# Reordering TensorE's queue around two sets of transposes, and moving a rounding from ScalarE to VectorE, in a one-core language-model tower

## The chip, the cores and the metric

The kernel runs on one core of a Trainium2 chip. A core has a matrix engine (TensorE, PE in the profile), a vector engine (VectorE, DVE), an activation engine (ScalarE, ACT), GpSimd (POOL) and a queue engine (SyncE, SP). Each works through its own list of instructions in order, and waits on semaphores that the others raise. The metric is the device time of one execution in microseconds; less is better.

## The reference, cut to what matters

4096 tokens (4 x 1024) go through an embedding made of three sine layers, then a gated block, then a feed-forward block. D is 256.

```python
# embedding: 16 bits of the id -> three sine layers of 64 -> 256
h = tok(ids)
# gated block on layernorm(h) = x
xn = rmsnorm(x) * w_mix
g, v, d = xn @ Wg.T + bg, xn @ Wv.T + bv, xn @ Wd.T + bd
x = x + scan(sigmoid(g) * tanh(v), 0.001 + 0.998 * sigmoid(d))    # h[t] = a[t]*h[t-1] + s[t]
xn = rmsnorm(x) * w_ffn
x = x + (silu(xn @ W_gate.T) * (xn @ W_up.T)) @ W_out.T           # 768 wide
h = h + x
# feed-forward block on layernorm(h)
u = round_to_1_256(layernorm(h) @ w1 + b1)                        # 1024 wide
y = interp(u, 33 points of exact gelu on [-4, 4])                 # 0 below, u above
y = round_to_1_256(y)
h = h + round_to_1_256(y @ w2 + b2)
```

## The kernel before

The tokens are cut into 8 chunks of 512 (NCH = 8), and a chunk into four row tiles of 128. The work is a software pipeline of three stages that every engine runs through together. Iteration i does stage 0 on chunk i (embedding, norms, the gvd products, the scan, the residual x2), stage 1 on chunk i - 1 (gate and up products, their product with W_out, the third norm, the product with w1), and stage 2 on chunk i - 2 (the gelu's interpolation and the down product with w2). `active(first, s)` says whether stage s has a chunk in this iteration. Iterations 0 and 1 fill the pipeline, 2 to 7 have all three stages, 8 and 9 drain it.

All order is written out by hand. In iterations 2 to 7 TensorE's list is: the embedding (L453); six gate and up pairs (`gate_up`, L499, 12 matmuls each, 72 in all) into the four PSUM banks `mmb[0..3]` in turn, with the W_out products (L515) set between and behind them into `rowb`; six folded gvd products (L486, L487); `down` for row tiles 0 and 1 (L526, 16 matmuls of 256 columns each); eight transposes of the third norm's rows `xn` into `trb` (L492, semaphore t4_mm, called t4 here); `down` for tile 2; a wait for t4_hi and t4_lo; eight transposes of the scan's result, also into `trb` (L627, t2_mm, called t2); eight w1 products b = 0..7 (L499, six matmuls each), with `down` for tile 3 behind b = 1 and the transposes of the second norm's rows (t3, L492) behind b = 6. A `down` half uses bank 2 (tiles 0, 1) or bank 3 (tiles 2, 3), and the product b = 3 takes bank 3 again once `final` has read it (y_rdy).

A column block is split for exactness into a rounded part, which ScalarE copies out of `trb` (`hi_parts`, t4_hi), and a rest, which VectorE subtracts (`lo_parts`, t4_lo, L909).

VectorE, in each gate and up step f, does the two products that make `sw` (L993, L998), and behind them the pieces of the gelu that `LATE` lists: `slopes` (L915, L917, L920) and `values` (L927). For a chunk, q = 0..3 counts pairs of blocks, so `slopes` and `values` are run four times on 128 x 1024. q = 0 and the slopes of q = 1 are done at the end of one iteration, the rest in the next. Behind step 5 come the scaled sines and their rests (L971, L976, L977, semaphore xs_lo, which TensorE's gvd products wait for), `values` of q = 3, then the sum h3 (L1014), its statistics (L948, L953), the third norm (L983), which needs GpSimd's rstd (L405), the scan (L1041, twice), `lo_parts`, `final` of half 0, the residual x2 (L1059), `final` of half 1, and the second norm (L1068).

`values` writes an int32 (256 times the value, rounded by the conversion), and ScalarE turns it back into a float in `ffn` (`ffn_values`, L699), which raises ffn_rdy; `down` waits for all four. ScalarE's own list in the gate and up steps is a tanh per step (L756), the embedding's rows (L744), and what `GRID` lists: `segments` (L684), `grid_values` (two gelus, L692 and L693) and `ffn_values`. Behind the transposes it runs `hi_parts`, the numerators (L802), the squares for the second norm (L806, with `trb` as a place to write), and more of the gelu.

In the last two iterations the gelu of chunk 7 is finished without any gate and up work beside it, and `last_down` takes its blocks as each ffn_rdy comes.

Of the kernel before, what the change touches and what calls it, by code (L numbers as in the profile page):

```python
# [27 lines left out]
P = 128  # L28
# [9 lines left out]
QUANT = 256.0  # L38
SEG = 64
LN_EPS, RMS_EPS = 1e-5, 1e-6  # L40
RA = 4
RG = 2
# [7 lines left out]
GRID = ((0, 2), (2, 0)), ((2, 1),), ((3, 0), (1, 2), (3, 1)), (), ((2, 2),), (), ()  # L50


def tower(nc, ids, ids_rows, w_sine, w_emb, impulse, vectors, w_gvd, w_gu, w_out, f_w1, f_w2, f_b2,
# [12 lines left out]
    with ExitStack() as ctx:  # L66
# [361 lines left out]
        def _(pe):  # L428
# [117 lines left out]
            def body(i, first, pair_):  # L546
# [49 lines left out]
                if first == NCH + 1:  # L596
                    last_down(i)
                elif active(first, 2):
                    wait(pe, ffn_rdy, i - 2, FP)
                    down(i, first, 0)  # L600
                    down(i, first, 1)
                    if first == NCH:
                        down(i, first, 2)
# [6 lines left out]
                if first == NCH:  # L610
                    down(i, first, 3)
                elif active(first, 2) and first < NCH:
                    down(i, first, 2)
                if first == 1:
                    keep_warm(rowb[1], WARM[3], sines3[:, 0])
                if active(first, 1):
# [5 lines left out]
                if active(first, 0):  # L622
                    wait(pe, scan_rdy, i, KD)
                    for half in range(2):
                        for t in (2 * half, 2 * half + 1):
                            for k in range(KD):
                                mm = pe.transpose(trb[half][:, (t % 2 * KD + k) * P:(t % 2 * KD + k + 1) * P],  # L627
                                                  gate_t[:, k, t * P:(t + 1) * P], ident[:])
                        mm.then_inc(t2_mm[0], 1)
                if first == 0:  # L630
                    keep_warm(rowb[1], WARM[4], sines3[:, 0])
                for b in range(FF):
# [4 lines left out]
                    if b == 1 and active(first, 2) and first < NCH:  # L637
                        down(i, first, 3)
# [8 lines left out]
        def _(act):  # L647
# [47 lines left out]

            def ffn_values(c, q):

                wait(act, interp_rdy, c, q + 1)
                nc.scalar.activation(ffn[:, 2 * q:2 * q + 2].rearrange("p b n -> p (b n)"),  # L699
                                     grid[:, q % RG, 0].bitcast(I32), ACT.Copy, scale=1.0 / QUANT).then_inc(ffn_rdy[0], 1)  # L700
# [30 lines left out]
            def body(i, first, pair_):  # L731
# [15 lines left out]
                if active(first, 1):  # L747
# [3 lines left out]
                    for f in range(FS + 1):  # L751
# [11 lines left out]
                        if active(first, 2):  # L763
                            for q, step in GRID[f]:
                                (segments, grid_values, ffn_values)[step](i - 2, q)
# [362 lines left out]
```

## Time and profile before

| | |
|---|---|
| median of 3 runs | 516.71 us (514.36 to 516.78) |
| the profiled execution | 516.68 us, of which the span of its instructions is 514.9 |
| TensorE busy | 473.0 us, 92% of the span |
| VectorE busy | 385.6 us, 75% |
| ScalarE busy | 311.7 us, 61% |
| GpSimd busy | 121.0 us, 23% |
| DMA | 20 GB/s over the span |

Times are measured from the span's start. A busy matrix engine is not one at its peak: its matmuls are pipelined, so that the listed duration of one (0.28 us for 256 columns, 0.39 for 512) is longer than the step from one start to the next. On the other engines also a listed duration overlaps the next instruction's start a little.

### The profile page before, as it was taken

What the parts mean: (1) busy time and instruction counts of PE and PEld (TensorE: products, weight loads), DVE (VectorE), ACT (ScalarE), POOL (GpSimd) and SP (SyncE); (2) the same over time, 40 slices, a digit from 0 to 9 for tenths busy, and PEclk for the clock granted to TensorE, in tenths of its full rate; (3) what the DMA queues carried; (4) which work ended last, traced back from release to release, by engine and by line L of the source; (5) the groups of instructions that cost most, each with busy time, mean ns of one, the idle gap of its engine ahead of it and who ended that gap; (6) DMA issues with size and microseconds to landing.
All of it is one profiled execution on the core that took longest, in us unless ns stands there. A gap on an engine that the chain in (4) does not pass through costs nothing.

```text
span 514.9 us, 6922 instructions
## 1 busy us (share of the span) xinstructions
PE 473.0 (92%) x2308; PEld 387.9 (75%) x2308; DVE 385.6 (75%) x627; ACT 311.7 (61%) x480; POOL 121.0 (23%) x151
## 2 busy tenths in 40 slices
PE   7856899699989999999989998999899999999965
PEld 4324578478888888788878888888788888789755
DVE  5777655659896798679777988688867976785585
ACT  3779313399338944687448843893478545961592
POOL 1042630222422052206111412214220621100000
PEclk9986999999999999999999999999999999999977
DMA  8600000000001000100001000100010000000101
GB/s 240 220 1 0 1 0 1 0 2 1 0 2 42 0 2 0 43 0 0 0 0 41 0 0 0 41 0 0 0 41 0 0 0 22 18 1 1 42 0 41
DMA packets 7859, 10.34 MB, mean 20 GB/s; under 512 B 735, under 2 KB 6946, under 8 KB 7842
## 3 DMA queue, kind: packets, MB, share of 16 engines
q1 hardware_dynamic: 7842, 10.12, 6.0%
q8 instruction: 9, 0.15, 0.1%
q14 instruction: 8, 0.07, 0.0%
HBM read 5.93 MB, written 4.19 MB: 20 GB/s over the span
## 4 chain that ended last, share of the span: by engine, by line
PE 68%; DVE 14%; ACT 9%; issue 5%; POOL 3%; DMA 1%; POOLq 0%; DVEq 0%; SPq 0%; ACTq 0%
PE bank L499 37%; PE bank L515 16%; PE bank L526 5%; PE bank L492 3%; DVE st L948 2%; POOL rstd L405 2%; PE bank L448 2%; DVE arena L983 2%; PE bank L453 2%; ACT arena L802 2%; PE bank L627 1%; DVE wf_lo L903 1%; DVE arena L1014 1%; DVE arena L943 1%; DVE bank L937 1%
## 5 line engine op out<-in xcount | busy, mean ns | idle before, releaser
L515 PE MATMUL bank<-wout,sw 128*128 128x256 f32 x384 | 85.5, 379 | 0.0
L499 PE MATMUL bank<-xt_a_hi,wgu_hi 128*128 128x512 f32 x192 | 77.7, 405 | 2.6 <-DVE arena L993 1.3
L515 PEld LDWEIGHTS bank<-wout,sw 128*128 128x128 f32 x384 | 72.3, 190 | 9.8
L499 PE MATMUL bank<-xt_a_lo,wgu_hi 128*128 128x512 f32 x192 | 74.8, 390 | 0.0
L499 PE MATMUL bank<-xt_a_hi,wgu_lo 128*128 128x512 f32 x192 | 74.8, 390 | 0.0
L917 DVE TENSOR_TENSOR arena<-arena 128x1024 f32<-128x1024 f32 x32 | 44.0, 1374 | 29.8 <-ACT arena L693 29.8
L802 ACT ACTIVATE arena<-bank,vecs 128x512 int16<-128x512 f32 x64 | 42.6, 679 | 38.7 <-PE bank L499 38.7
L526 PE MATMUL bank<-wf_hi,ffn 128*128 128x256 f32 x224 | 54.4, 283 | 0.0
L756 ACT ACTIVATE arena<-bank 128x512 f32<-128x512 f32 x48 | 28.9, 601 | 41.2 <-PE bank L499 39.3
L526 PE MATMUL bank<-wf_lo,ffn 128*128 128x256 f32 x224 | 53.6, 279 | 0.0
L499 PE MATMUL bank<-xt_b_hi,wf_hi 128*128 128x512 f32 x128 | 52.5, 410 | 0.7
L499 PE MATMUL bank<-xt_b_hi,wf_lo 128*128 128x512 f32 x128 | 50.6, 395 | 0.0
L499 PE MATMUL bank<-xt_b_lo,wf_hi 128*128 128x512 f32 x128 | 50.6, 395 | 0.0
L699 ACT ACTIVATE ffn<-arena 128x1024 fp32r<-128x1024 int32 x32 | 34.0, 1061 | 21.2 <-DVE arena L927 21.2
L499 PEld LDWEIGHTS bank<-xt_a_hi,wgu_hi 128*128 128x128 f32 x192 | 36.1, 188 | 11.5 <-DVE arena L993 2.0
L526 PEld LDWEIGHTS bank<-wf_hi,ffn 128*128 128x128 f32 x224 | 42.0, 188 | 0.6
L526 PEld LDWEIGHTS bank<-wf_lo,ffn 128*128 128x128 f32 x224 | 42.0, 188 | 0.4
L499 PEld LDWEIGHTS bank<-xt_a_lo,wgu_hi 128*128 128x128 f32 x192 | 36.0, 188 | 7.7
L499 PEld LDWEIGHTS bank<-xt_a_hi,wgu_lo 128*128 128x128 f32 x192 | 36.1, 188 | 7.3
L920 DVE SCALAR_TENSOR_TENSOR arena<-arena 128x1024 f32<-128x1024 f32 x32 | 39.5, 1234 | 1.1
L927 DVE SCALAR_TENSOR_TENSOR arena<-arena 128x1024 int32<-128x1024 f32 x32 | 39.5, 1233 | 0.6
L993 DVE SCALAR_TENSOR_TENSOR arena<-arena,bank 128x512 f32<-128x512 f32 x48 | 32.7, 681 | 8.3 <-ACT arena L756 7.8
(122 smaller groups left out, 905.6 us busy)
## 6 DMA issues: line engine op xcount, KB each, us to landing
out<-arena SPq DMA_DIRECT2D x7, 512.0 KB, 3.0
arena<-f_w SPq DMA_DIRECT2D x2, 1024.0 KB, 12.9
arena<-w_gu SPq DMA_DIRECT2D x1, 1536.0 KB, 8.2
arena<-w_gvd SPq DMA_DIRECT2D x1, 768.0 KB, 4.8
arena<-w_out SPq DMA_DIRECT2D x1, 768.0 KB, 9.9
out<-arena SPq DMA_DIRECT2D x2, 256.0 KB, 2.2
arena<-ids SPq DMA_DIRECT2D x2, 128.0 KB, 3.4
arena<-w_sine SPq DMA_DIRECT2D x1, 192.0 KB, 3.6
```

The costliest lines, as they stand in the source:

```text
L405: nc.gpsimd.tensor_tensor(rstd3[:], pin3[:], expo[:, 0:NT], ALU.pow).then_inc(ln3_rdy[0], 1)
L492: mm = pe.transpose(trb[k][:, t * P:(t + 1) * P], src[:, t, k * P:(k + 1) * P], ident[:])
L499: mm = pe.matmul(dst, lhs, rhs, start=n == 0, stop=n == len(terms) - 1)
L515: mm = pe.matmul(dst, sw[:, a, rows_], wout[0][:, f, :], start=f == 0 and t % 2 == 0, stop=f == FS - 1 and t % 2 == 1, skip_group_check=True)
L526: mm = pe.matmul(mmb[use % 4][:, t % 2 * D:(t % 2 + 1) * D], ffn[:, b, t * P:(t + 1) * P], wf2[e][:, b, :], start=b == 0 and e == 0, stop= ...
L699: nc.scalar.activation(ffn[:, 2 * q:2 * q + 2].rearrange("p b n -> p (b n)"), grid[:, q % RG, 0].bitcast(I32), ACT.Copy, scale=1.0 / QUANT ...
L756: nc.scalar.activation(th[:, f % 2], mmb[(GU0 + 2 * f) % 4][:], ACT.Tanh, scale=0.5).then_inc(th_rdy[0], 1)
L802: nc.scalar.activation(num[:, b], src, ACT.Identity, bias=f1_b[:, b:b + 1]).then_inc(num_rdy[0], 1)
L917: V.tensor_tensor(g[:, 1], g[:, 1], g[:, 0], ALU.subtract).then_inc(diff_rdy[0], 1)
L920: V.scalar_tensor_tensor(out=g[:, 1], in0=g[:, 1], scalar=QUANT / SEG, in1=num2[:, q], op0=ALU.mult, op1=ALU.mult).then_inc(prod_rdy[0], 1)
L927: V.scalar_tensor_tensor(out=g[:, 0].bitcast(I32), in0=g[:, 0], scalar=QUANT, in1=g[:, 1], op0=ALU.mult, op1=ALU.add).then_inc(interp_rdy[ ...
L993: V.scalar_tensor_tensor(out=th[:, f % 2], in0=th[:, f % 2], scalar=1.0, in1=gate, op0=ALU.add, op1=ALU.mult).then_inc(sg_rdy[0], 1)
```

## The change

Four things change together.

1. TensorE's list in iterations with all stages: `down` of tiles 0, 1 and 2 now stands ahead of both sets of transposes; t4 and t2 follow one another; then comes `down` of tile 3; then the wait for t4_hi and t4_lo; then the eight w1 products with nothing between them but t3.
2. t2 is written to `rowb` in place of `trb`, so it need not wait until `trb` has been emptied. x2 reads from `rowb`, and ScalarE's squares use `rowb` as their place to write and stand ahead of the first numerator.
3. The rounding of the gelu: `slopes` no longer scales by 256, `values` writes a float, and a new VectorE instruction adds and subtracts a large constant (STEP), which rounds to multiples of 1/256, and writes `ffn`. ScalarE's `ffn_values` is gone, and `GRID` is packed tighter: both gelu pieces of q = 2 in step 0, segments of q = 3 in step 1, gelus of q = 3 in step 2.
4. VectorE does both halves of x2 first and then both halves of `final`.

```diff
@@
+STEP = ROUND / QUANT
@@
-GRID = ((0, 2), (2, 0)), ((2, 1),), ((3, 0), (1, 2), (3, 1)), (), ((2, 2),), (), ()
+GRID = ((2, 0), (2, 1)), ((3, 0),), ((3, 1),), (), (), (), ()
@@ TensorE
                 elif active(first, 2):
                     wait(pe, ffn_rdy, i - 2, FP)
-                    down(i, first, 0)
-                    down(i, first, 1)
-                    if first == NCH:
-                        down(i, first, 2)
+                    for t in range(NT - 1):
+                        down(i, first, t)
...
                 if active(first, 1):
                     wait(pe, xn3_rdy, i - 1, 1)
                     to_columns(xn, t4_mm)
-                if first == NCH:
-                    down(i, first, 3)
-                elif active(first, 2) and first < NCH:
-                    down(i, first, 2)
                 if first == 1:
                     keep_warm(rowb[1], WARM[3], sines3[:, 0])
+                if active(first, 0):
+                    wait(pe, scan_rdy, i, KD)
+                    for half in range(2):
+                        for t in (2 * half, 2 * half + 1):
+                            for k in range(KD):
+                                mm = pe.transpose(rowb[half][:, (t % 2 * KD + k) * P:(t % 2 * KD + k + 1) * P],
+                                                  gate_t[:, k, t * P:(t + 1) * P], ident[:])
+                        mm.then_inc(t2_mm[0], 1)
+                if first == 0:
+                    keep_warm(trb[1], WARM[4], sines3[:, 0])
+                if active(first, 2) and first <= NCH:
+                    down(i, first, 3)
                 if active(first, 1):
                     wait(pe, t4_hi, i - 1, KD)
                     wait(pe, t4_lo, i - 1, KD)
...
-                if active(first, 0):
-                    wait(pe, scan_rdy, i, KD)
...
-                if first == 0:
-                    keep_warm(rowb[1], WARM[4], sines3[:, 0])
                 for b in range(FF):
...
-                    if b == 1 and active(first, 2) and first < NCH:
-                        down(i, first, 3)
@@ ScalarE
-            def ffn_values(c, q):
-
-                wait(act, interp_rdy, c, q + 1)
-                nc.scalar.activation(ffn[:, 2 * q:2 * q + 2].rearrange("p b n -> p (b n)"),
-                                     grid[:, q % RG, 0].bitcast(I32), ACT.Copy, scale=1.0 / QUANT).then_inc(ffn_rdy[0], 1)
...
-                if active(first, 2) and first <= NCH:
-                    ffn_values(i - 2, FP - 1)
...
+                if active(first, 0):
+                    wait(act, x2_rdy, i, 2)
+                    for t in range(NT):
+                        ins = nc.scalar.activation(rowb[t // 2][:, t % 2 * D:(t % 2 + 1) * D], x2[:, t], ACT.Square,
+                                                   accum_out=ss[:, t:t + 1])
+                    ins.then_inc(sq_rdy[0], 1)
                 for b in range(FF):
...
-                    if first == NCH:
-                        ffn_values(i - 1, 1)
-                        grid_values(i - 1, FP - 1)
-                        for q in range(2, FP):
-                            ffn_values(i - 1, q)
-                    else:
-                        grid_values(i - 1, 1)
+                    grid_values(i - 1, FP - 1 if first == NCH else 1)
@@ VectorE
-                V.scalar_tensor_tensor(out=g[:, 1], in0=g[:, 1], scalar=QUANT / SEG, in1=num2[:, q], op0=ALU.mult,
-                                       op1=ALU.mult).then_inc(prod_rdy[0], 1)
+                V.tensor_tensor(g[:, 1], g[:, 1], num2[:, q], ALU.mult).then_inc(prod_rdy[0], 1)
...
-                V.scalar_tensor_tensor(out=g[:, 0].bitcast(I32), in0=g[:, 0], scalar=QUANT, in1=g[:, 1], op0=ALU.mult,
+                V.scalar_tensor_tensor(out=g[:, 0], in0=g[:, 1], scalar=1.0 / SEG, in1=g[:, 0], op0=ALU.mult,
                                        op1=ALU.add).then_inc(interp_rdy[0], 1)
+                wait(dve, interp_rdy, c, q + 1)
+                V.tensor_scalar(ffn[:, 2 * q:2 * q + 2].rearrange("p b n -> p (b n)"), g[:, 0], STEP, STEP, ALU.add,
+                                ALU.subtract).then_inc(ffn_rdy[0], 1)
...
-                if active(first, 2):
-                    final(i - 2, parity, 0, down_bank[0])
...
-                        V.scalar_tensor_tensor(out=flat(x2), in0=trb[half][:], scalar=0.5, in1=flat(x), op0=ALU.mult,
+                        V.scalar_tensor_tensor(out=flat(x2), in0=rowb[half][:], scalar=0.5, in1=flat(x), op0=ALU.mult,
...
                 if active(first, 2):
-                    final(i - 2, parity, 1, down_bank[1])
+                    for half in range(2):
+                        final(i - 2, parity, half, down_bank[half])
```

## Rows read from the trace of the kernel before

**Rows 1.** By stretch: us, busy PE, PEld, DVE, ACT, POOL, granted clock, DMA.
```profile
169.55:224.72 55.17, 53.71 (x281) 45.89 (x281) 44.18 (x71) 35.03 (x56) 14.68 (x17) 1.00 0.03 10
```

**Rows 2.** Timeline of TensorE, one iteration: start us, us, what, idle before.
```profile
202.96 0.28 PE L526 MATMUL bank<-wf_lo,ffn 128*128 128x256 f32 x1
203.97 1.09 PE L492 MATMUL bank<-ident,arena 128*128 128x128 f32 x8 [0.73 <-DVE arena L983]
...
206.67 0.28 PE L526 MATMUL bank<-wf_lo,ffn 128*128 128x256 f32 x1
207.56 1.07 PE L627 MATMUL bank<-ident,arena 128*128 128x128 f32 x8 [0.62 <-issue]
...
214.32 0.40 PE L499 MATMUL bank<-xt_b_lo,wf_hi 128*128 128x512 f32 x1
214.83 0.50 PE L499 MATMUL bank<-xt_b_hi,wf_hi 128*128 128x512 f32 x1
...
232.73 0.39 PE L499 MATMUL bank<-xt_a_hi,wgu_hi 128*128 128x512 f32 x1
...
251.51 0.59 PE L486 MATMUL bank<-xs_main,wc_main 128*128 128x512 f32 x1
```

**Rows 3.** Timeline of VectorE, from the scan to the second norm's rests.
```profile
203.83 2.45 DVE L1041 TENSOR_TENSOR_SCAN arena<-arena,carry 128x512 f32<-128x512 f32 x2
...
214.09 0.69 DVE L943 SCALAR_TENSOR_TENSOR arena<-bank,arena 128x512 f32<-128x512 int32 x1
...
217.46 2.04 DVE L917 TENSOR_TENSOR arena<-arena 128x1024 f32<-128x1024 f32 x1 [1.30 <-ACT arena L693]
...
221.94 1.28 DVE L909 TENSOR_TENSOR xt_a_lo<-bank,xt_a_hi 128x512 fp32r<-128x512 f32 x2
```

**Rows 4.** Timeline of VectorE, gate and up steps up to h3.
```profile
229.59 1.22 DVE L927 SCALAR_TENSOR_TENSOR arena<-arena 128x1024 int32<-128x1024 f32 x1
...
238.68 0.69 DVE L993 SCALAR_TENSOR_TENSOR arena<-arena,bank 128x512 f32<-128x512 f32 x1 [0.29 <-ACT arena L756]
...
249.06 0.69 DVE L977 TENSOR_TENSOR xs_rest<-arena,xs_rest 32x512 fp32r<-32x512 f32 x1
...
252.00 0.69 DVE L1014 TENSOR_TENSOR arena<-bank,arena 128x512 f32<-128x512 f32 x1 [0.99 <-PE bank L515]
```

**Rows 5.** Timeline of ScalarE, gate and up steps 0 and 1.
```profile
228.12 1.09 ACT L699 ACTIVATE ffn<-arena 128x1024 fp32r<-128x1024 int32 x1
...
230.11 0.62 ACT L756 ACTIVATE arena<-bank 128x512 f32<-128x512 f32 x1
230.59 1.09 ACT L692 ACTIVATE arena<-arena 128x1024 f32<-128x1024 int16 x1
231.53 1.18 ACT L693 ACTIVATE arena<-arena,quarter 128x1024 f32<-128x1024 int16 x1
```

**Rows 6.** Groups of instructions on VectorE: count, busy us, mean ns, idle before.
```profile
L854 DVE TENSOR_SCALAR arena<-arena 128x512 f32<-128x512 f32 x12 | 5.1, 424 | 3.3 <-ACT arena L706 3.3
...
L1044 DVE TENSOR_SCALAR b2t<-b2t 128x256 f32<-128x256 f32 x1 | 0.3, 266 | 0.0
```

**Rows 7.** Timeline of GpSimd: the rows of x, and the sum with h.
```profile
184.58 3.20 POOL L395 TENSOR_SCALAR arena<-arena,nmean,scales 128x256 f32<-128x256 f32 x4 [0.27 <-POOL scales L387]
...
215.91 2.51 POOL L416 TENSOR_TENSOR arena<-arena 128x1024 f32<-128x1024 f32 x1 [2.12 <-DVE arena L1068]
```

**Rows 8.** Timeline of VectorE: beside L395; iterations 1, 7 and 8.
```profile
187.32 0.75 DVE L915 TENSOR_SCALAR arena<-arena 128x1024 int16<-128x1024 int16 x1
...
112.45 1.28 DVE L909 TENSOR_TENSOR xt_a_lo<-bank,xt_a_hi 128x512 fp32r<-128x512 f32 x2
...
442.88 1.28 DVE L909 TENSOR_TENSOR xt_a_lo<-bank,xt_a_hi 128x512 fp32r<-128x512 f32 x2
...
490.78 1.22 DVE L927 SCALAR_TENSOR_TENSOR arena<-arena 128x1024 int32<-128x1024 f32 x1
```

**Rows 9.** Timeline of ScalarE: the last rounding of the last chunk.
```profile
506.70 1.06 ACT L699 ACTIVATE ffn<-arena 128x1024 fp32r<-128x1024 int32 x1 [2.86 <-DVE arena L927]
```

More of the change, by code:

```diff
@@ L621, in body @@
                         pe.wait_ge(s_wlo_p, 1)
-                if active(first, 0):
-                    wait(pe, scan_rdy, i, KD)
[L624 to L629, printed above, removed]
-                if first == 0:
-                    keep_warm(rowb[1], WARM[4], sines3[:, 0])
                 for b in range(FF):
@@ L764, in body @@
                             for q, step in GRID[f]:
-                                (segments, grid_values, ffn_values)[step](i - 2, q)
+                                (segments, grid_values)[step](i - 2, q)
                 elif active(first, 0):
@@ L802, in body @@
                         nc.scalar.activation(num[:, b], src, ACT.Identity, bias=f1_b[:, b:b + 1]).then_inc(num_rdy[0], 1)
-                    if b == 0 and active(first, 0):
-                        wait(act, x2_rdy, i, 2)
-                        for t in range(NT):
-                            ins = nc.scalar.activation(trb[t // 2][:, t % 2 * D:(t % 2 + 1) * D], x2[:, t], ACT.Square,
-                                                       accum_out=ss[:, t:t + 1])
-                        ins.then_inc(sq_rdy[0], 1)
                     if active(first, 1) and (b == 2 or first == NCH and b in (4, 6)):
-                        if b == FF - 2:
-                            ffn_values(i - 1, 0)
                         grid_values(i - 1, b // 2 - 1)
```

## The prediction

> **What bounds the kernel now.** I read the busy shares first, then the busy time by stretches, then the chain of waits, and last the timelines of the engines around the places where that chain leaves TensorE. TensorE is busy 92% of the span. Iterations 2 to 7 are alike, 55.2 us each, and in one of them TensorE has work for 53.7 by the profile's count, at full granted clock, while VectorE has 44.2 and ScalarE 35.0 [rows 1]. So an iteration is TensorE's list plus the moments in which it stands still, and the reader should look for those moments. The step from one matmul start to the next is 0.12 us for 256 columns and 0.23 for 512, so an honest idle time is the next start less the last start less that step. There are three [rows 2]:
>
> - before t4: the last matmul of `down` tile 1 starts at 202.96, TensorE is free at 203.08, and t4 starts at 203.97. 0.89 us, for the third norm on VectorE (L983).
> - before t2: the last of tile 2 starts at 206.67, free at 206.79, t2 starts at 207.56. 0.77 us. The scan ended at 206.28 [rows 3]; what is missing is `trb`, which the rests of t4 still read.
> - before b = 3: free at 214.55, start at 214.83. 0.28 us, for `final` of half 1, which ends at 214.78 [rows 3], because `down` tile 3 stood only two products ahead.
>
> Together 1.94 us, and that times the iterations is the most that a reordering can give: some 12 us.
>
> **The change, part by part.** All times below are on the clock of one iteration of before.
>
> TensorE's list has the same instructions. With three tiles of `down` ahead of t4 it is free at 203.08 + 1.88 = 204.96 (16 steps of 0.12). If nothing else moved, the third norm would be long ready, t4 would run 204.96 to 205.82, and t2 would wait for the scan, 206.28, instead of for `trb`. t2 (0.85), tile 3 (1.93 with its first step) and two products (2.89), one more (1.40): b = 3 would start at 206.34 + 7.07 = 213.41 against 214.83, a gain of 1.42 us. The 0.28 is gone, as `final` has two more products' time. The wait for t4_lo is hidden behind tile 3: the rests would end about 207.6, the products start at 209.1.
>
> But VectorE's list gets longer, by one rounding per q. The trace has no such instruction on 1024 floats. From below it can't be under the 0.42 us of the same operation on 512 floats, from above it should not be over the 1.23 of a two-input pass over 1024 [rows 6, 4]. The same form takes 0.27 on 256 and 0.42 on 512 [rows 6]; that line reaches 0.74 at 1024. I take 0.72 on the queue, with the wait for its input (0.09) in it and the overlap with the next instruction (0.08) out. The product that loses its scale is still a two-input pass over 1024 elements, 1.22 [rows 4], and keeps its length. ScalarE loses 32 instructions of 1.06 us [rows 9], 34 us in all, but it is busy only 35 of 55 us [rows 1], so this pays only where ScalarE's order sets something: at the very end.
>
> Where the roundings fall matters. From 225.7 to 251.0 VectorE is practically full (0.29 us before step 3's silu, 0.8 for ScalarE's copy of the sines). Three of them stand ahead of h3.
>
> - Rounding of q = 1, behind L927 at 229.59 [rows 4]: VectorE would be ready for the next silu at 231.5. ScalarE is later: between 228.12 and the tanh of step 1 at 230.11 stand a rounding (0.95 to the next start) and segments (1.04); in place of the rounding come two gelus, 0.94 from one start to the next and 1.05 for the second (1.18 less the overlap), so the tanh starts at 231.16 [rows 5] and the silu at 231.8, 1.05 us later than before. It ends at 232.5. TensorE's seventh product into the same bank (gate step 3) starts at 232.73 [rows 2]: 0.2 to spare.
> - The tanh of step 3 is now early (both gelus of q = 3 stand in step 2 without a rounding beside them), so the idle 0.29 before 238.68 [rows 4] goes, and with it 0.08 of overlap: late by 0.68.
> - Rounding of q = 2: late by 1.40. The sines' rests end at 249.75 + 1.40 = 251.15, and the gvd products that need them start at 251.51 [rows 2, 4]: hidden, 0.36 to spare.
> - Rounding of q = 3: late by 2.12. h3 waited 0.99 us for TensorE before 252.00 [rows 4], 1.06 with the overlap; that is used up and h3 is late by 1.06. `down` needs ffn_rdy well after that rounding: it hides there.
>
> What is queued behind h3 is the statistics, GpSimd's rstd, the third norm, the scan: all late by 1.06. So t4 starts at 205.03 (TensorE free at 204.96) and the scan ends at 207.34 [rows 3]. t2 starts at 207.40, b = 3 at 207.40 + 7.07 = 214.47 against 214.83. The gain is 0.36 us an iteration out of 1.94: TensorE's idle time doesn't go, it moves to one wait of 1.5 us between t4 and t2.
>
> The rounding of q = 0 stands ahead of the second norm's rests (L909, 221.94 [rows 3]). Its cover is a collision that goes away: L917 at 217.46 takes 2.04 us instead of 1.23 while GpSimd adds x2 and h from 215.91 to 218.42 [rows 3, 7]. With x2 first and the squares ahead of the first numerator, xn2 is ready more than a microsecond sooner and so is that add. So 0.81 pays 0.72, and L909 stays at about 222.0; the next gate product needs it at 223.9, also in the new order.
>
> The Trainium skill's page "SBUF — State Buffer", section "SBUF: two separate sides", says that VectorE and GpSimd share a pair of ports as an exclusive lock, taken by a whole instruction; this trace agrees, 2.04 us against 1.23.
>
> The ends. Iteration 1: t2 need no longer wait for `trb`, and ScalarE's chain to the first gelu begins 1.1 us sooner; the rounding of q = 0 ahead of L909 (112.45 [rows 8]) takes 0.7 of that: 0.4 gained. Iteration 7: gate products of iteration 8 have no embedding ahead of them and start when L909 ends, 444.16 [rows 8], which doesn't move: nothing gained in this one. So five iterations gain 0.36, 1.8 us. The last chunk: from L927 of q = 0 at 490.78 [rows 8] VectorE now has 1.26 and a rounding (0.64), then three times mask (0.34), three passes (3.78) and rounding (0.64), 14.3 for the three: 16.2 in all, ready at 507.0. Before, the last ffn came from ScalarE at 507.76 [rows 9]. 0.8 gained.
>
> Sum: 0.4 + 1.8 + 0.8 = 3.0 us. The profiled execution took 516.68 us (514.9 of span and 1.8 around it), equal to the median of 516.71 within 0.03: 516.7 - 3.0 = 513.7 us.
>
> **The rivals.**
>
> *A little more lateness eats the gain.* The 0.36 is what is left when h3 is 1.06 late. What speaks for it: a one-input VectorE instruction took 0.75 instead of 0.42 us while GpSimd wrote x [rows 8, 7], and the rounding of q = 2 (at 242.0) now falls into just that stretch, since the statistics before it are late by 1.05: 0.33 more, up to the 0.8 of one such GpSimd instruction. Against it: the mask (L915) that stood there moves out of it, at +0.33 in one parity. The spare 0.2 at gate step 3 and 0.36 at gvd are as thin. Gain nil in the five iterations: 516.7 - 1.2 = 515.5; 0.3 lost in each: 517.
>
> By the Trainium skill's rule of the lock ("SBUF — State Buffer", "SBUF: two separate sides") the rounding would wait for the whole GpSimd instruction that runs when it comes; with an even chance over its 0.8 us that is 0.4, and the sum would be 515.7.
>
> *VectorE becomes the bound, slower.* If a rounding takes 1.23 us, a whole pass, it adds 0.5 at each place. h3 is late by 2.6, b = 3 starts at 216.0, 1.1 later than before; five times 5.7. The last chunk takes 4 x 0.5 more: 1.2 worse than before instead of 0.8 better, and 0.7 at the two other ends: 524.3. It decides from a total lateness of 1.06 + 0.36 = 1.4 us, that is 0.84 per rounding. Against it stand the two rows of that form, both at half a full pass for their length.
>
> The Trainium skill's page "Perfetto Trace Analysis", section "Optimizing Scalar/DVE Operations", advises to move work to ScalarE when VectorE is saturated, which is the reverse of this edit; in the gate and up steps of this trace VectorE is full, over the iteration it is at 44.2 of 55.2 us. Taken as the bound it would give this rival's time.
>
> *The roundings cost nothing on the path.* VectorE has some 11 us idle in an iteration. If h3 isn't late, the gain is 1.42 in five iterations, 7.1, and 1.2 at the ends: 508.4. It needs all three in about 1.0 us of slack. Against: from 225.7 to 251.0 there is hardly any idle time to take.
>
> **How the numbers follow.** My forecast (513.7, own range 512 to 515): 0.42. Little or no gain (515 to 518): 0.31. Hidden roundings or half of it (507 to 512): 0.15. Slower (over 519): 0.12. The likeliest gives the time. The range for 8 in 10 is 508.5 to 519: it cuts the far half of the third and the fourth. 0.5% is 2.6 us, about what a measurement of this kernel tells from no change: faster is under 514.1, slower over 519.3. Most of my own case lies under 514.1 (0.33), and the third (0.15), and a little of the second: 0.49 faster, 0.38 within, 0.13 slower.
>
> **What would show it.** In the timeline of TensorE: one idle stretch of about 1.5 us before t2, ended by the scan (L1041's), hardly any before t4, none before b = 3, none at gate step 3 and at the gvd products. The rounding at 0.7 us, h3 about 1.1 later after the gvd start than before, its wait for TensorE gone. L917's 2.04 us gone. The last chunk paced by VectorE. The prediction is wrong if the rounding is near 1.2, if gvd or gate step 3 begins to wait, or if the idle before t2 is well under or over 1.5 us.

## The result

The changed kernel takes 513.5 us (median of 20 runs, 510.9 to 517.0) against 516.3 for the kernel before (20 runs); the ratio is 0.9953, with a 95% interval of 0.9934 to 0.9972. Beside the first experiments, on one chip with them, it was 0.9967 (0.9949 to 0.9985). So the change gains some 2 to 3 us, about 0.4%, which is real but at the edge of what the measurement can tell. The forecast was 513.7. Two of the 20 runs of the kernel before, at 553.0 and 2632 us, are slow ones and left out of the ratio.

### The profile page after: what moved, and what is told of

It reads as the page before. It is cut to its first block and busy times, and to the rows that moved or that the text cites. A ratio compares the mean times of both kernels' runs of the same rounds, so it can differ in the third digit from the quotient of the medians.

```text
span 509.1 us, 6916 instructions
## 1 busy us (share of the span) xinstructions
PE 467.4 (92%) x2308; PEld 384.0 (75%) x2308; DVE 410.2 (81%) x659; ACT 281.3 (55%) x448; POOL 122.6 (24%) x151
## 5 line engine op out<-in xcount | busy, mean ns | idle before, releaser
L500 PE MATMUL bank<-xt_a_hi,wgu_hi 128*128 128x512 f32 x192 | 78.3, 408 | 3.5 <-DVE arena L974 1.4
L500 PE MATMUL bank<-xt_a_hi,wgu_lo 128*128 128x512 f32 x192 | 74.9, 390 | 0.0
L500 PE MATMUL bank<-xt_a_lo,wgu_hi 128*128 128x512 f32 x192 | 74.8, 390 | 0.0
L896 DVE TENSOR_TENSOR arena<-arena 128x1024 f32<-128x1024 f32 x32 | 39.1, 1221 | 19.8 <-ACT arena L688 19.8
L527 PE MATMUL bank<-wf_hi,ffn 128*128 128x256 f32 x224 | 54.0, 283 | 0.0
L527 PE MATMUL bank<-wf_lo,ffn 128*128 128x256 f32 x224 | 53.2, 279 | 0.0
L500 PE MATMUL bank<-xt_b_hi,wf_hi 128*128 128x512 f32 x128 | 51.3, 401 | 0.2 <-issue 0.2
L500 PE MATMUL bank<-xt_b_lo,wf_hi 128*128 128x512 f32 x128 | 50.6, 395 | 0.0
L500 PE MATMUL bank<-xt_b_hi,wf_lo 128*128 128x512 f32 x128 | 50.6, 395 | 0.0
L500 PEld LDWEIGHTS bank<-xt_a_hi,wgu_hi 128*128 128x128 f32 x192 | 36.0, 188 | 13.9 <-DVE arena L974 2.7
L527 PEld LDWEIGHTS bank<-wf_hi,ffn 128*128 128x128 f32 x224 | 42.0, 188 | 0.4
L527 PEld LDWEIGHTS bank<-wf_lo,ffn 128*128 128x128 f32 x224 | 42.1, 188 | 0.1
L500 PEld LDWEIGHTS bank<-xt_a_lo,wgu_hi 128*128 128x128 f32 x192 | 36.0, 188 | 7.8
L500 PEld LDWEIGHTS bank<-xt_a_hi,wgu_lo 128*128 128x128 f32 x192 | 36.1, 188 | 7.1
L899 DVE TENSOR_TENSOR arena<-arena 128x1024 f32<-128x1024 f32 x32 | 39.3, 1227 | 1.1
L974 DVE SCALAR_TENSOR_TENSOR arena<-arena,bank 128x512 f32<-128x512 f32 x48 | 32.5, 678 | 9.4 <-ACT arena L745 9.2
L771 ACT ACTIVATE arena<-bank,vecs 128x512 f32<-128x512 f32 x48 | 29.1, 696 | 17.9 <-PE bank L488 17.8
## 6 DMA issues: line engine op xcount, KB each, us to landing
out<-arena SPq DMA_DIRECT2D x7, 512.0 KB, 3.0
```

The lines of the kernel that those rows point to most:

```text
L500: mm = pe.matmul(dst, lhs, rhs, start=n == 0, stop=n == len(terms) - 1)
L527: mm = pe.matmul(mmb[use % 4][:, t % 2 * D:(t % 2 + 1) * D], ffn[:, b, t * P:(t + 1) * P], wf2[e][:, b, :], start=b == 0 and e == 0, stop= ...
L771: nc.scalar.activation(gvd[:, g, k], mmb[(GVD0 + n) % 4][:], ACT.Tanh, bias=gvd_b[:, g, k:k + 1], scale=1.0 if g == 1 else 0.5).then_inc(g ...
L896: V.tensor_tensor(g[:, 1], g[:, 1], g[:, 0], ALU.subtract).then_inc(diff_rdy[0], 1)
L899: V.tensor_tensor(g[:, 1], g[:, 1], num2[:, q], ALU.mult).then_inc(prod_rdy[0], 1)
L974: V.scalar_tensor_tensor(out=th[:, f % 2], in0=th[:, f % 2], scalar=1.0, in1=gate, op0=ALU.add, op1=ALU.mult).then_inc(sg_rdy[0], 1)
```

## The profile after

The profiled execution of the changed kernel took 510.9 us (span 509.1), the shortest of its 20, so its span is not to be set against the 514.9 of before as a whole. Stage by stage it can be. The table has the time from the first gate product of one iteration to that of the next, from the timelines of TensorE.

| stretch | before | after | difference | forecast |
|---|---|---|---|---|
| start to iteration 1's gate products | 58.00 | 55.57 | -2.43 | 0 |
| iteration 1 | 55.98 | 55.32 | -0.66 | -0.4 |
| iteration 2 | 55.20 | 54.92 | -0.28 | -0.36 |
| iteration 3 | 55.17 | 54.90 | -0.27 | -0.36 |
| iteration 4 | 55.29 | 54.85 | -0.44 | -0.36 |
| iteration 5 | 55.18 | 54.77 | -0.41 | -0.36 |
| iteration 6 | 55.29 | 54.87 | -0.42 | -0.36 |
| iteration 7 | 54.15 | 54.46 | +0.31 | 0 |
| iterations 8 and 9 | 70.60 | 69.45 | -1.15 | -0.8 |

The first line is scatter and no gain. The gvd products of iteration 0 start at 38.98 us in the one and at 36.53 in the other, and up to there the change left the work as it was; from them to the gate products it takes 19.0 us in both. Eleven traces with the new order have 55.6 to 58.3 us in this line. The rest is 3.3 us; forecast 3.0.

The last line is scatter in part. Eight traces have the last chunk's work alike, with its rounding on VectorE: five take 69.3 to 69.6 us, and three take 70.5, as long as the kernel before. In all eight the last ffn is ready 62.1 to 62.2 us after the stretch begins, where before it was 63.5. From the first start of the last 16 matmuls to the last start it is 2.2 to 2.4 us in the five and 3.4 in the three. In one of those three the granted clock is 0.50, the lower level of 1.2 GHz, in these 5 us and on to the last matmul (stretch, us, busy PE, PEld, DVE, ACT, POOL, granted clock, DMA):

```profile
494.00:499.00 5.00, 3.78 (x16) 3.49 (x16) 4.86 (x7) 0.00 (x0) 0.00 (x0) 0.50 0.00 0
```

Before, the same 16 took 1.9 us at 1.00, which is 2.4 GHz. So 1.4 us are gained up to the last ffn, and at the end 1.15 of it is left in the changed kernel's trace and 0.1 in those three.

The heart of an iteration, in TensorE's timeline of the changed kernel (start us, us, what, idle before; L493 is t4, L616 is t2, L527 is `down`, L500 the products):

```profile
201.63 0.28 PE L527 MATMUL bank<-wf_lo,ffn 128*128 128x256 f32 x1
201.97 1.09 PE L493 MATMUL bank<-ident,arena 128*128 128x128 f32 x8
204.34 1.09 PE L616 MATMUL bank<-ident,arena 128*128 128x128 f32 x8 [1.28 <-DVE arena L1022]
205.19 0.36 PE L527 MATMUL bank<-wf_hi,ffn 128*128 128x256 f32 x1
...
207.09 0.39 PE L500 MATMUL bank<-xt_b_hi,wf_hi 128*128 128x512 f32 x1
```

These answer to [rows 2]. Of the three idle moments of before one is large and one is small: t4 starts 0.22 us after TensorE is free, and then TensorE stands until the scan (L1022) is done, 1.28 us by the profile, 1.5 from the step of the transposes before. The products of w1 then run through with no wait for `final`.

VectorE in the same kernel (L995 is h3, L908 the rounding, L894 the mask, L888 the rests, L974 the silu):

```profile
192.98 1.22 DVE L905 SCALAR_TENSOR_TENSOR arena<-arena 128x1024 f32<-128x1024 f32 x1
194.24 0.69 DVE L908 TENSOR_SCALAR ffn<-arena 128x1024 fp32r<-128x1024 f32 x1
194.85 1.28 DVE L995 TENSOR_TENSOR arena<-bank,arena 128x512 f32<-128x512 f32 x2
...
201.84 2.44 DVE L1022 TENSOR_TENSOR_SCAN arena<-arena,carry 128x512 f32<-128x512 f32 x2
...
212.06 1.73 DVE L894 TENSOR_SCALAR arena<-arena 128x1024 int16<-128x1024 int16 x1 [1.04 <-ACT arena L679]
214.62 1.23 DVE L896 TENSOR_TENSOR arena<-arena 128x1024 f32<-128x1024 f32 x1 [0.83 <-ACT arena L688]
...
228.40 0.69 DVE L974 SCALAR_TENSOR_TENSOR arena<-arena,bank 128x512 f32<-128x512 f32 x1 [0.50 <-ACT arena L745]
...
238.61 0.94 DVE L908 TENSOR_SCALAR ffn<-arena 128x1024 fp32r<-128x1024 f32 x1
```

GpSimd's add of x2 and h in the same kernel, which answers to [rows 7]:

```profile
211.10 2.40 POOL L417 TENSOR_TENSOR arena<-arena 128x1024 f32<-128x1024 f32 x1 [1.25 <-DVE arena L1048]
```

The add now runs beside the mask (1.73 us) and is over when L896, the pass that it slowed before, starts at 1.23 us. The rounding takes 0.69 us, and h3 follows it with no idle time: it starts 1.71 us behind the gvd products' start (193.14), where it was 0.49 behind (251.51 and 252.00, [rows 2, 4]). It is 1.2 us late in this iteration and 1.0 to 1.3 in iterations 2 to 7, where 1.06 was forecast. One rounding in an iteration takes 0.94, the one beside GpSimd's writing of x.

That is one source of lateness beyond the forecast. Another is in ScalarE's timeline:

```profile
224.49 1.18 ACT L679 ACTIVATE arena<-arena,floor_t 128x1024 int16<-128x1024 int16 x1
225.78 1.06 ACT L687 ACTIVATE arena<-arena 128x1024 f32<-128x1024 int16 x1
226.74 1.15 ACT L688 ACTIVATE arena<-arena,quarter 128x1024 f32<-128x1024 int16 x1
227.79 0.57 ACT L745 ACTIVATE arena<-bank 128x512 f32<-128x512 f32 x1
```

The gelu (L687) reads what the segments (L679) just before it write, so it starts 1.29 us after them, not the 1.04 that an independent instruction needed [rows 5]. The tanh of step 1 is that much later again, its silu on VectorE waits 0.50 for it, and TensorE misses its bank at gate step 3:

```profile
228.85 0.39 PE L500 MATMUL bank<-xt_a_lo,wgu_hi 128*128 128x512 f32 x1
229.14 0.50 PE L500 MATMUL bank<-xt_a_hi,wgu_hi 128*128 128x512 f32 x1
229.48 0.40 PE L500 MATMUL bank<-xt_a_hi,wgu_lo 128*128 128x512 f32 x1
```

From the first gate product to the first W_out product it is 11.24 to 11.33 us in iterations 4 to 7 and 11.20 and 11.27 in those before them, where it was 11.10 (11.02 in the first): 0.14 to 0.23 lost.

Busy time by stretch (us, busy PE, PEld, DVE, ACT, POOL with their counts, granted clock, DMA), one iteration, beside [rows 1]:

```profile
165.81:220.71 54.90, 53.56 (x283) 45.78 (x281) 47.34 (x75) 31.21 (x52) 15.20 (x17) 1.00 0.03 10
```

VectorE has 3.2 us more, ScalarE 3.8 less, and the iteration is 0.27 shorter.

## Experiments

They ran on three chips, each time beside the kernel before (516.4, 515.5 and 515.6 us), and every ratio is to the runs on the same chip. The steady iteration in the texts is that of iterations 3 to 6.

**The changed kernel again.** 

> The changed kernel itself, beside the next three on one chip. Both theories: its known ratio to before, 0.995, or 513.5 us; in its trace one wait of about 1.5 us before t2 in each of six iterations, and 0.2 us at gate step 3.

514.3 us, ratio 0.9967 (0.9949 to 0.9985). Iterations of 54.7 to 55.0, as in the trace above.

**The order without the roundings.** The changed kernel, with `values`, `ffn_values` and `GRID` as before.

```diff
-GRID = ((2, 0), (2, 1)), ((3, 0),), ((3, 1),), (), (), (), ()
+GRID = ((0, 2), (2, 0)), ((2, 1),), ((3, 0), (1, 2), (3, 1)), (), ((2, 2),), (), ()
...
-                V.tensor_scalar(ffn[...], g[:, 0], STEP, STEP, ALU.add, ALU.subtract).then_inc(ffn_rdy[0], 1)
... (ffn_values on ScalarE and the scaled slopes and values on VectorE, as before)
```

> The new order of TensorE's queue, rowb for t2, squares and x2 first, but the rounding on ScalarE as before. My theory (the three roundings on VectorE ahead of h3 make it 1.06 us late, and the scan behind it sets t2): h3 is not late, the wait before t2 falls from 1.5 to about 0.5 us, some 1.1 us less in an iteration than the changed kernel and nothing lost at gate step 3, but 0.7 us more in the last chunk: 516.3 - 8 = 508 to 509 us. Rival (the wait before t2 is the scan's own, the roundings are hidden): within 1 us of the changed kernel, 513 to 514 us.

504.6 us, ratio 0.9757 (0.9735 to 0.9780). Iterations of 53.4 to 53.5. t2 comes 9.9 us behind the gvd start instead of 11.0, and gate step 3 has its 11.10 again. The line of its TensorE timeline for t2:

```profile
255.01 1.03 PE L493 MATMUL bank<-ident,arena 128*128 128x128 f32 x8
256.48 1.09 PE L616 MATMUL bank<-ident,arena 128*128 128x128 f32 x8 [0.44 <-DVE arena L1036]
```

The wait fell from some 1.2 us by the profile to 0.44, as the theory had it. But the whole is better than the 508 to 509 expected: the order alone is worth 1.8 us in a steady iteration of before and not 1.4, and iterations 1 and 7 give 1.4 and 1.6 too (54.57 against 55.98, 52.56 against 54.15), because no rounding stands ahead of the rests that start the next gate products. VectorE in iteration 7 shows it, first before, then changed, then this kernel (the pass that reads the gelus, then the rests):

```profile
438.39 2.05 DVE L917 TENSOR_TENSOR arena<-arena 128x1024 f32<-128x1024 f32 x1 [1.30 <-ACT arena L693]
442.88 1.28 DVE L909 TENSOR_TENSOR xt_a_lo<-bank,xt_a_hi 128x512 fp32r<-128x512 f32 x2
```

```profile
433.89 1.22 DVE L896 TENSOR_TENSOR arena<-arena 128x1024 f32<-128x1024 f32 x1 [0.92 <-ACT arena L688]
438.28 1.28 DVE L888 TENSOR_TENSOR xt_a_lo<-bank,xt_a_hi 128x512 fp32r<-128x512 f32 x2
```

```profile
427.34 1.23 DVE L912 TENSOR_TENSOR arena<-arena 128x1024 f32<-128x1024 f32 x1 [0.86 <-ACT arena L688]
431.01 1.28 DVE L904 TENSOR_TENSOR xt_a_lo<-bank,xt_a_hi 128x512 fp32r<-128x512 f32 x2
```

From t2 (428.49, 423.53 and 416.98) to the rests it is 14.39, 14.75 and 14.03 us. The rounding costs 0.72. The pass is 0.82 shorter with the new order, but ScalarE's gelu lets it start only 10.36 us behind t2 instead of 9.90, so less than 0.4 of that comes through.

**The roundings without the order.** The kernel before, with the rounding on VectorE and the new `GRID`.

> The order of before, with the rounding on VectorE and the tighter list for ScalarE. My theory: h3 1.06 us late with no third tile of down ahead of t4 to cover it, so the wait before t4 grows from 0.9 to 2.0 us, 0.2 more at gate step 3, six times, and 0.8 gained in the last chunk: 516.3 + 6 to 7 = about 523 us. Rival (roundings hidden): 515.5 us, before less the gain in the last chunk.

526.7 us, ratio 1.0194 (1.0171 to 1.0217). Iterations 4 to 6 are 1.1 to 1.4 us longer than before, the seventh 1.9; t4 comes 8.6 to 8.8 us behind the gvd start, where it was 7.6:

```profile
259.14 1.09 PE L492 MATMUL bank<-ident,arena 128*128 128x128 f32 x8 [0.73 <-DVE arena L983]
```

```profile
266.32 1.09 PE L493 MATMUL bank<-ident,arena 128*128 128x128 f32 x8 [1.93 <-DVE arena L970]
```

That is the price my theory gives for an iteration. Some 4 us beyond it are in iterations 1 to 3 (57.1, 58.5 and 57.3). 0.7 of it is the rounding of q = 0 ahead of the rests in iteration 1; in the rest the granted clock fell for a while. Its windows, and those of the kernel of the next experiment, whose iteration 2 has it as well (same columns as above):

```profile
113.00:118.00 5.00, 3.60 (x9) 2.82 (x10) 3.95 (x6) 3.21 (x5) 0.00 (x0) 0.66 0.00 0
```

```profile
113.15:118.00 4.85, 4.85 (x14) 3.89 (x15) 3.23 (x5) 3.20 (x8) 0.00 (x0) 0.65 0.01 3
118.00:123.00 5.00, 5.00 (x23) 4.13 (x22) 3.52 (x5) 4.88 (x6) 0.00 (x0) 1.00 0.00 0
```

In both, the clock is at its lower level (0.50, 1.2 GHz) for some 3 us of this stretch and at the higher one (1.00, 2.4 GHz) around it: 14 matmuls in 4.85 us, against 23 in 5.0 behind it. TensorE had stood for 1.6 and 1.1 us just ahead of it. The changed kernel's trace has 1.05 us of idle time at the same place and 1.00 behind it. In the kernel with the roundings alone the clock also falls to 0.55 to 0.60 for 4 us behind its wait of 1.9 us for t4 in iterations 2 and 3, and does not behind the same wait in iteration 4. The traced execution, 528.1 us, is one of the two longest of its six.

**Work into the wait.** The changed kernel with `down` of tile 3 between t4 and t2.

```diff
                     to_columns(xn, t4_mm)
+                if active(first, 2) and first <= NCH:
+                    down(i, first, 3)
                 if active(first, 0):
                     wait(pe, scan_rdy, i, KD)
...
-                if active(first, 2) and first <= NCH:
-                    down(i, first, 3)
```

> The changed kernel with tile 3 of down moved from behind t2 to between t4 and t2, so that TensorE has 1.9 us of work while the scan ends. My theory (only the place of the scan in VectorE's list holds TensorE up, its queue could run ahead elsewhere): the 1.5 us before t2 become 0, in six iterations 8 to 9 us less than the changed kernel: 505 us. Rival (VectorE with its roundings is the bound, and paces the whole iteration): the wait comes back ahead of the gate products or at gvd, 511 to 513 us.

506.4 us, ratio 0.9800 (0.9779 to 0.9821). Steady iterations of 53.4 to 53.7, 1.2 shorter than those of the changed kernel. Its transposes:

```profile
257.76 1.09 PE L493 MATMUL bank<-ident,arena 128*128 128x128 f32 x8
260.59 1.03 PE L618 MATMUL bank<-ident,arena 128*128 128x128 f32 x8
```

There is no wait before t2 at all, and of the 1.5 us only 0.1 to 0.25 came back elsewhere, ahead of the w1 products. So VectorE with its roundings does not pace the iteration; TensorE's own order made it wait for the scan.

**The tanh of step 1 early.** The changed kernel with one list moved.

```diff
-GRID = ((2, 0), (2, 1)), ((3, 0),), ((3, 1),), (), (), (), ()
+GRID = ((2, 0),), ((2, 1),), ((3, 0), (3, 1)), (), (), (), ()
```

> The changed kernel with ScalarE's two gelus of q = 2 moved behind the tanh of step 1 (and segments and gelus of q = 3 both in step 2). My theory (TensorE's 0.15 to 0.25 us at gate step 3 are the late tanh of step 1, which also makes everything behind it on VectorE later, h3 too): gate step 3 waits for nothing, h3 0.3 sooner, the wait before t2 0.3 shorter: 0.4 to 0.5 us in each of six iterations, 2.5 us less than the changed kernel in all. Rival (the rounding of q = 1 on VectorE is what makes that silu late): no change.

510.0 us, ratio 0.9897 (0.9877 to 0.9917), against 0.9953 and 0.9967: 3 us gained. Gate step 3 is back at 11.10, t2 at 10.65 behind the gvd start in iterations 4 to 6 (11.0 in the changed kernel), the steady iteration is 54.2 to 54.4. ScalarE's tanh of step 1 and the transposes t2:

```profile
225.71 0.62 ACT L745 ACTIVATE arena<-bank 128x512 f32<-128x512 f32 x1
```

```profile
258.70 1.09 PE L616 MATMUL bank<-ident,arena 128*128 128x128 f32 x8 [1.00 <-DVE arena L1022]
```

The late tanh cost about 0.5 us an iteration: TensorE's wait for the bank, and all that stands behind the late silu on VectorE. But the edit takes two gelus from ahead of that tanh, which now starts 4.8 us after the first gate product instead of 7.1. How much of the 0.5 us is the 0.25 between segments and gelu was not run alone; the silu waited 0.50 us for the tanh, and 0.25 is half of that.

**One rounding fewer ahead of h3.** q = 3 on ScalarE, the others on VectorE.

```diff
+                if active(first, 2) and first <= NCH:
+                    ffn_values(i - 2, FP - 1)
...
-                                (slopes, values)[step](i - 2, q)
+                                (slopes, values)[step](i - 2, q, q != FP - 1)
...
-                        values(i - 2, FP - 1)
+                        values(i - 2, FP - 1, False)
```

> The changed kernel, but the rounding of q = 3 alone is done by ScalarE while the loop runs (the last chunk stays on VectorE). My theory (each rounding ahead of h3 passes one to one into the wait before t2): that wait falls from 1.5 to about 0.9 us, gate step 3 as in the changed kernel; 0.6 us in each of five or six iterations, 3.5 us less: 510 us. Rival (only the sum of all three matters, past a point): no change, 513.5; or all of the gain of the order alone, 505.

512.6 us, ratio 0.9948 (0.9930 to 0.9966): the time of the changed kernel, so neither my theory nor, as it stood, the rival's reason. h3 does start 0.7 us sooner (1.0 behind the gvd start). Yet t2 comes as late as ever. GpSimd has the reason; first this kernel, then the changed one (L365 is the decay, which reads the third gvd tanh; L406 the rstd of the third norm):

```profile
252.08 1.20 POOL L365 TENSOR_SCALAR arena<-arena 128x512 f32<-128x512 f32 x1 [11.04 <-ACT arena L779]
253.37 0.51 POOL L404 TENSOR_SCALAR pin<-mv 128x4 f32<-128x4 f32 x1
253.96 1.01 POOL L406 TENSOR_TENSOR rstd<-pin,expo 128x4 f32<-128x4 f32 x1
```

```profile
250.96 0.63 POOL L365 TENSOR_SCALAR arena<-arena 128x512 f32<-128x512 f32 x1 [9.91 <-ACT arena L771]
253.12 0.47 POOL L404 TENSOR_SCALAR pin<-mv 128x4 f32<-128x4 f32 x1 [1.53 <-DVE mv L934]
253.67 1.33 POOL L406 TENSOR_TENSOR rstd<-pin,expo 128x4 f32<-128x4 f32 x1
```

The rounding on ScalarE comes after two on VectorE, so at 249.13, on top of the gvd products, and the six tanhs wait behind it; the decay that stands ahead of rstd in GpSimd's list waits for the third of them and then takes 1.20 us instead of 0.63. rstd is done at 254.97, in the changed kernel at 255.00. The 0.7 us were handed from VectorE to a chain through ScalarE and GpSimd. TensorE feels the late tanhs too: its last gvd products wait up to 0.6 us for a bank in each of these iterations, and t4 comes 9.5 to 9.8 us behind the gvd start instead of 8.6 to 8.9. t2 still waits for the scan behind that, so it hides there.

**One rounding more ahead of h3.** q = 3 rounded twice in iterations 2 to 8.

```diff
                 wait(dve, interp_rdy, c, q + 1)
+                if twice:
+                    V.tensor_scalar(g[:, 1], g[:, 0], STEP, STEP, ALU.add, ALU.subtract)
                 V.tensor_scalar(ffn[...], g[:, 0], STEP, STEP, ALU.add, ALU.subtract).then_inc(ffn_rdy[0], 1)
...
-                        values(i - 2, FP - 1)
+                        values(i - 2, FP - 1, True)
```

> The changed kernel with the rounding of q = 3 done twice in iterations 2 to 9 (once more into the spare half of the gelu's buffer): one more VectorE instruction of 0.69 us ahead of h3, nothing else moved. My theory (VectorE's time ahead of h3 passes one to one into the wait before t2): t2 0.6 us later behind the gvd start, 3.7 us more in six iterations than the changed kernel. Rival (there is slack left in that chain, which is why one rounding fewer did not help): no change.

517.9 us, ratio 1.0047 (1.0026 to 1.0068). Steady iterations of 55.3 to 55.5 against 54.7 to 55.0, and t2 0.6 us later behind the gvd start:

```profile
203.31 1.09 PE L493 MATMUL bank<-ident,arena 128*128 128x128 f32 x8 [0.69 <-DVE arena L966]
205.68 1.09 PE L616 MATMUL bank<-ident,arena 128*128 128x128 f32 x8 [1.28 <-DVE arena L1024]
```

The time ahead of h3 passes one to one in this kernel, where VectorE has no slack left: the wait shows at t4 (0.69), because TensorE's work up to it is used up, and the one before t2 stays. Adding is a cleaner test than taking away: it gives no other engine anything to do. It also shows on how little the gain stood: 0.6 us more ahead of h3 and the changed kernel is slower than the one before.

**The same on top of the fill.** 

> The same second rounding on top of tile 3 of down between t4 and t2. My theory: TensorE reaches t4 only 0.1 to 0.2 us after the third norm is ready, so the wait appears there instead: 0.5 us in six iterations, 3 us more than the fill alone. Rival (the fill has made VectorE's list free again): no change.

511.1 us, ratio 0.9894 (0.9859 to 0.9928). Steady iterations of 54.0 to 54.3, 0.6 longer than with the fill alone, as expected. The median is 4.7 us longer and not 3: four of the six runs lie at 510.9 to 512.0 and two at 507.2 and 508.3, and in the trace, one of the four, iteration 1 takes 1.2 us more than in the fill's, at a granted clock of 0.70 over 95 to 100 us where that has 1.00.

```profile
258.93 1.09 PE L493 MATMUL bank<-ident,arena 128*128 128x128 f32 x8 [0.63 <-DVE arena L966]
```

So with the fill the third norm is just in time, and the next microsecond on VectorE would be paid at t4.

**The fill with the rounding on ScalarE.** 

> Tile 3 of down between t4 and t2, and the rounding on ScalarE. My theory: two tiles' worth of work now cover the third norm and the scan, so TensorE waits for nothing from the gvd products to t3; against the order alone (504.6) the last 0.5 us before t2 go in six iterations, and against the fill with the rounding on VectorE the 0.2 at gate step 3: 501 us. Rival (the next thing is late at once, the rests of t4 or the rests of t3): no better than the order alone.

501.3 us, ratio 0.9711 (0.9690 to 0.9732). Iterations 2 to 6 are 53.0 each. The window of one:

```profile
217.60:270.62 53.02, 53.02 (x283) 45.90 (x281) 43.43 (x72) 35.12 (x56) 14.57 (x17) 1.00 0.03 10
```

TensorE's busy time is the whole of it.

**The fill with the rounding on VectorE and the tanh early.** 

> Tile 3 of down between t4 and t2, rounding on VectorE, and the tanh of step 1 ahead of the gelus of q = 2. My theory: no wait left in an iteration but at t4, so as quick as with the rounding on ScalarE: iterations of 53.0 us, about 501.5 us in all. Rival (the rounding on VectorE still costs): 503 to 505 us.

503.3 us, ratio 0.9762 (0.9736 to 0.9788), with steady iterations of 53.1 to 53.3. In the loop the roundings now cost 0.1 us an iteration, near the nothing of my theory; the whole is 2 us slower, as the rival had it. In the two traces 1.3 of it is in iterations 1 and 7 (55.29 against 54.60, 52.96 against 52.32), where the rounding of q = 0 stands ahead of the rests that start the next gate products, and which my expectation had left out.

**The last chunk's rounding on VectorE.** The fill with ScalarE's rounding in the loop and VectorE's for the last chunk alone.

> The same, with the rounding of the last chunk alone on VectorE (nothing runs beside it there): my theory 0.7 us less than the one above, 500.5 us; rival: the same time, the last chunk is paced by something else.

500.8 us, ratio 0.9722 (0.9699 to 0.9746), against 501.3 and 0.9711: no difference. The last ffn is ready 62.5 us after iteration 8's first gate product instead of 63.4, so the step is true. But the last block of matmuls takes it back: from its first start to its last it is 3.2 us in this kernel and 1.9 in the other. In the windows of the last stretch, with 16 matmuls each, first this kernel and then the one with ScalarE's rounding:

```profile
490.00:494.00 4.00, 3.61 (x16) 3.32 (x16) 1.12 (x3) 0.00 (x0) 0.00 (x0) 0.57 0.00 0
```

```profile
492.30:496.00 3.70, 2.15 (x16) 1.95 (x16) 1.85 (x3) 0.04 (x1) 0.00 (x0) 1.00 0.00 0
```

So the two traces differ in the clock as well as in the edit, and what the edit is worth at one clock stays open.

## Why the prediction came out, and which of its steps missed

- *TensorE's lost time in an iteration, 1.94 us in three places.* Right: with work in each of them, iterations shrink from 55.2 to 53.0, and TensorE waits for nothing. That is 2.2 us. The extra 0.2 I had taken at nothing. Part of it is a longer first step: from one start to the next it was 0.32 us for the first w1 product behind t2 and 0.34 for b = 3 behind its wait, 0.23 otherwise (b = 0 to t3 takes 9.8 us in the changed kernel, and took 12.15, of which 1.88 were tile 3 and 0.28 the wait). The other part is that I read the wait before t2 in an iteration where it is 0.12 shorter than in every other one.
- *The rounding at 0.72 us on the queue.* Right, 0.69 listed. The rival of a whole pass (1.23) falls.
- *h3 late by 1.06 and the wait handed to t2.* Right in mechanism, shown from both sides: order without roundings, t2 1.1 sooner; one rounding more, 0.6 later. In size 1.0 to 1.3 instead of 1.06.
- *Gate step 3, 0.2 to spare.* Wrong. TensorE waits there 0.15 to 0.23 us in six iterations, because the tanh of step 1 starts 0.25 later than I had it: I took two dependent instructions on ScalarE at the step of two independent ones. The kernel with the tanh early has 11.10 us again and is 3 us quicker, though that edit moves the tanh by more than this 0.25. The loss was hidden in the sum by the 0.2 of the longer steps, which nearly cancels it; both were missing.
- *The collision with GpSimd goes, and pays the rounding of q = 0.* Half right. L917's 2.04 us are gone (1.23). GpSimd's add now meets the mask, at 1.73 instead of 0.42 us, and that costs nothing, since ScalarE's gelu comes 0.83 later anyway. But that later gelu also takes back half of the 0.81: behind t2 the rests start 14.75 us in iteration 7 instead of 14.39, so 0.36 of the rounding was not paid. The Trainium skill's "SBUF — State Buffer", section "SBUF: two separate sides", has the shared ports as a lock for a whole instruction; the trace agrees to about 0.1 us: the mask, at 212.06, ends at 213.79, and GpSimd's add ran from 211.10 to 213.50, to which the mask's own 0.42 would add up to 213.92.
- *The rounding of q = 2 beside GpSimd.* It took 0.94 in the trace, 0.25 more, less than the 0.33 that the first rival named. What it adds to h3's lateness was not run apart.
- *Iteration 7, nothing gained or lost.* Missed by 0.3: VectorE's rests end 3.4 us behind t3's start where they ended 2.7 behind it, for t3 comes 0.37 sooner behind t2 and the rests 0.36 later, as above. Without the rounding it is 2.8 (the order alone).
- *Iterations 8 and 9, 0.8.* Here 1.15 in the trace, and the agreement has luck in it, since other traces of the same code there show no gain at all. The last ffn comes 1.4 us sooner, not 0.8: from the w1 products on it gained 0.85, as forecast, and 0.5 came earlier, nearly all of it at t4. There h3 starts 0.1 sooner, and a gap of 0.3 us in its statistics (L953) is gone; why stays open.
- *The rival of hidden roundings, 508.4 us.* Its premise was run (the order without them) and gave 504.6. I had the order's worth too low by more than 4 us: 0.35 in each steady iteration, and 1.0 and 1.6 in iterations 1 and 7, where I had counted as if the rounding ahead of the rests were still there. Against that stand the 0.8 of the last chunk, which the order alone does not give.

The forecast of 513.7 is then a sum with the right large terms and small misses of both signs. That it meets the median within 0.2 us is luck in part: the misses of 0.2 us in an iteration are more than half of its gain of 0.36, and the last stretch alone differs by 1.2 us between traces of the same code.

The Trainium skill's "Perfetto Trace Analysis", section "Optimizing Scalar/DVE Operations", says that moving work to ScalarE may make sense when VectorE is saturated. In this kernel it is the better choice: with each order the rounding on ScalarE is quicker (516.4 against 526.7, 504.6 against 514.3, and for the fill 501.3 against 506.4, or 503.3 with the tanh early). But VectorE was at 47.3 of 54.9 us, and what made it matter was the full stretch ahead of h3 and its place in TensorE's list, not the share.

## What to carry to other kernels

Ask of an added instruction what stands behind it in its own queue up to the next thing the bottleneck engine waits for; what exceeds the slack there passes one to one, whatever the engine's busy share: here 1.0 us was hidden and the rest was not. When two edits come together, one that makes slack and one that spends it, run them apart: here one is worth 12 us and the other costs 10, and the pair looked like a change of 2 to 3. And where the bottleneck waits for another engine at one place, look first for work of its own that can stand there.

## What the runs showed of the hardware that I had not expected

- Granted clock. Ahead of iteration 2's gate products TensorE stood for 1.6 and 1.1 us in two of the traces, and behind it the clock was at the lower level for some 3 us (0.65 to 0.66 over 5 us); in the changed kernel's trace it stood for 1.05 us there and the clock stayed at 1.00. It costs 1.3 us in such an iteration (12.6 instead of 11.3 us from the first gate product to the first W_out product). In the last 4 us it was 0.57 in one kernel and 1.00 in another, and from the first start of the last 16 matmuls to the last it took 3.2 against 1.9 us, which ate a gain of 0.9. These are differences that traces show; how much of the spread of the changed kernel's runs (510.9 to 517.0) they make was not traced.
- The start, up to iteration 1's gate products, takes 55.6 to 58.3 us. TensorE's clock is not all of the reason: the changed kernel's trace leads by 1.6 us at the second set of transposes (22.33 against 23.95), and over 2 to 20 us its clock was 0.81 and that of before 1.00.
- On ScalarE a gelu that reads what the segments just before it wrote starts 1.29 us after them; a tanh that does not need them starts after 1.04 to 1.05. The segments are 1024 elements.
- A VectorE instruction can be held to four times its length: the mask of 0.42 us took 1.73, and 1.97 at most, beside GpSimd's add.
- It goes the other way too: with q = 3 rounded on ScalarE, GpSimd's decay (252.08 to 253.28) took 1.20 us instead of 0.63, beside a VectorE instruction with two inputs in SBUF that ran from 252.14 to 252.80.
